# The last row of a graph attention stage: residual and rectified aggregate added by TensorE in a PSUM bank

### What does this kernel compute?

```
def _gat_conv(x, W, att_src, att_dst, b, src, dst):
    h = (x @ W).reshape(n, HEADS, HID)
    ...
    msg = h[src] * alpha[:, :, None]
    out = jax.ops.segment_sum(msg, dst, num_segments=n)
    return out.reshape(n, HEADS * HID) + b
...
h = jax.nn.elu(_gat_conv(h, W2, att_src2, att_dst2, b2, src, dst))
...
x = _layernorm(x + h, axis=-1)      # (x - mean) / sqrt(var + 1e-5)
```

### Which lines change?

TensorE, through the identity matrix, adds `x3` and `above` of each tile into a PSUM bank `base`, four 128x256 float32 products a pair, ahead of the sums of the pair two further on. VectorE then forms `y = min(ex, 1) + base` in one pass. The constant -1 is left out: the normalization removes any constant of a row. `v` and its semaphore go; `ex` and `above` are free when `added` is counted, `x3` when `laid` is. The lags of `ys`, `weights`, `stds` and `outs` grow by one half step each.

```diff
-        ex, above, v = ([ph.sb(f"{k}{s}", row) for s in range(R)] for k in ("ex", "above", "v"))
+        ex, above = ([ph.sb(f"{k}{s}", row) for s in range(R)] for k in ("ex", "above"))
         pg = ph.ps("pg", [P, GT, BANK])
+        base = [ph.ps(f"base{s}", row) for s in range(R)]
...
                 def load_x3(t):
-                    need(sp, added, t, back=R)
+                    need(sp, laid, t, back=R)
                     load(sp, x3s, x3, in_x3, t, 0)
...
-                in_turn(pe, [(1, 0, sums)])
+                def bases(t):
+                    s = t.slot(R)
+                    need(pe, exped, t)
+                    landed(pe, in_x3, t, 16)
+                    need(pe, added, t, back=R)
+                    for j in range(GT):
+                        pe.matmul(base[s][:, j, :], g["ident"][:], x3[s][:, j, :], start=True, stop=False)
+                        last = pe.matmul(base[s][:, j, :], g["ident"][:], above[s][:, j, :], start=False, stop=True)
+                    last.then_inc(laid, 1)
+
+                in_turn(pe, [(5, 0, bases), (1, 0, sums)])
...
                     need(act, joined, t)
-                    need(act, lifted, t, back=R)
+                    need(act, added, t, back=R)
...
-                in_turn(act, [(14, 0, outs), (7, 0, stds), (4, 0, elus)])
+                in_turn(act, [(15, 0, outs), (8, 0, stds), (4, 0, elus)])
...
                 def ys(t):
                     s, r = t.slot(R), t.slot(RG)
-                    need(dve, exped, t)
-                    dve.scalar_tensor_tensor(v[s][:], ex[s][:], 1.0, above[s][:], ALU.min, ALU.add).then_inc(lifted, 1)
-                    yield
-                    need(dve, lifted, t)
-                    landed(dve, in_x3, t, 16)
+                    need(dve, laid, t)
                     need(dve, made, t, back=RG)
-                    dve.scalar_tensor_tensor(y[r][:], v[s][:], -1.0, x3[s][:], ALU.add, ALU.add).then_inc(added, 1)
+                    dve.scalar_tensor_tensor(y[r][:], ex[s][:], 1.0, base[s][:], ALU.min, ALU.add).then_inc(added, 1)
...
-                in_turn(dve, [(9, 0, weights), (5, 0, ys), (3, 0, joins), (2, 0, carries), (0, 0, hots)], steps, links=(3, 0), rounds=3)
+                in_turn(dve, [(10, 0, weights), (6, 0, ys), (3, 0, joins), (2, 0, carries), (0, 0, hots)], steps, links=(3, 0), rounds=3)
```

More of the change, by code:

```diff
@@ L2801, in last_gat_phase @@
         own = [ph.sb(f"own{s}", [P, GT, HEADS]) for s in range(R)]
-        ex, above, v = ([ph.sb(f"{k}{s}", row) for s in range(R)] for k in ("ex", "above", "v"))
+        ex, above = ([ph.sb(f"{k}{s}", row) for s in range(R)] for k in ("ex", "above"))
         pg = ph.ps("pg", [P, GT, BANK])
+        base = [ph.ps(f"base{s}", row) for s in range(R)]
         got = ph.ring("got", RG)
         in_lo = ph.ring("in_lo", R)
-        hotted, sized, summed, carry_done, joined, exped, lifted = (
-            ph.sem(n) for n in ("hotted", "sized", "summed", "carry_done", "joined", "exped", "lifted"))
+        hotted, sized, summed, carry_done, joined, exped, laid = (
+            ph.sem(n) for n in ("hotted", "sized", "summed", "carry_done", "joined", "exped", "laid"))
         ps = tiled(g["p2"], NQ)
```

### Where does the old version spend its time?

One profiled execution on the slowest core, in us unless ns is written; L12 is line 12 of the kernel. 1 busy time (PEld: TensorE's weight loads), 2 busy tenths in 40 slices (PEclk: granted clock), 3 DMA queues, 4 the chain that ended last, 5 costly groups with the idle time before them and its releaser, 6 DMA issues. The chain is left out here.

```text
span 6556.9 us, 110833 instructions
## 1 busy us (share of the span) xinstructions
PE 4933.0 (75%) x24742; PEld 3960.3 (60%) x24742; DVE 4777.7 (73%) x16418; ACT 3220.5 (49%) x6941; POOL 3389.3 (52%) x3190
## 2 busy tenths in 40 slices
PE   2978869959998999797877899998959992003443
PEld 2514447847777888776655688888747771002343
DVE  5797768857886687597656787884568955458997
ACT  0007867746664355155666444441635535572554
POOL 0067777767774720264333322224715547774777
PEclk6559989979998899699999999996979985555555
DMA  2005679524444676286666555654746655563555
GB/s 63 1 4 182 200 145 159 179 89 139 142 135 125 206 242 226 64 249 199 198 181 176 195 197 193 200 188 135 206 130 189 185 158 167 145 183 113 184 182 156
DMA packets 695419, 1050.70 MB, mean 160 GB/s; under 512 B 233386, under 2 KB 293245, under 8 KB 695072
## 3 DMA queue, kind: packets, MB, share of 16 engines
q1 hardware_dynamic: 561760, 786.19, 38.8%
q0 software_dynamic: 133312, 261.08, 15.5%
HBM read 627.62 MB, written 420.63 MB: 160 GB/s over the span
## 5 line engine op out<-in xcount | busy, mean ns | idle before, releaser
L968 POOL DMA_INDIRECT rows<-t_p,srcpos x396 | 452.1, 1142 | 421.2 <-POOLq L140 181.3
L968 POOL DMA_INDIRECT rows<-t_z,srcpos x198 | 224.1, 1132 | 557.6 <-PE pa L2495 449.8
L1917 POOL DMA_INDIRECT got<-t_scores,srcpos x396 | 424.5, 1072 | 124.0 <-issue 123.7
L2861 PE MATMUL pg<-rows,hot 128*128 128x256 f32 x396 | 236.9, 702 | 303.1 <-DVE ag L2909 290.7
L968 POOL DMA_INDIRECT rows<-t_x,srcpos x198 | 198.2, 1001 | 484.2 <-POOLq L140 383.5
L968 POOL DMA_INDIRECT rows<-t_xz,srcpos x198 | 201.5, 1018 | 358.6 <-PE pa L2323 280.0
L1951 PE MATMUL bank<-ident,cols 128*99 128x128 f32 x36 | 6.4, 346 | 463.7 <-DVE cols L2014 463.7
L673 POOL DMA_INDIRECT nodelo<-t_holes,rankx x198 | 205.9, 1040 | 276.5 <-DMA t_holes<-holesT 216.5
L1011 DVE SCALAR_TENSOR_TENSOR aT<-aT,wside 128x2 f32<-128x2 f32 x1584 | 272.9, 214 | 57.3 <-ACT aT L1756 10.5
L1933 PE MATMUL bank<-bytile,hot 128*128 128x8 f32 x1188 | 254.4, 361 | 49.1 <-DVE hot L1988 49.1
L2861 PEld LDWEIGHTS pg<-rows,hot 128*128 128x128 f32 x396 | 103.8, 322 | 309.1 <-issue 255.1
(11 more groups left out here) (578 smaller groups left out, 17741.8 us busy)
## 6 DMA issues: line engine op xcount, KB each, us to landing
t_x<-x SPq DMA_DIRECT2D x198, 256.0 KB
t_p<-p SPq DMA_DIRECT2D x198, 256.0 KB
phi<-t_p SPq DMA_DIRECT2D x198, 256.0 KB
plo<-t_p SPq DMA_DIRECT2D x198, 256.0 KB
slotb<-t_slotrow SPq DMA_DIRECT2D x66, 576.0 KB, 4.1
t_x<-x1s SPq DMA_DIRECT2D x99, 256.0 KB
t_xz<-x1s SPq DMA_DIRECT2D x99, 256.0 KB
xs<-t_x SPq DMA_DIRECT2D x99, 256.0 KB
```

Source lines behind the costliest of these rows:

```text
L968: pool.indirect_dma_start(out[:, j, :], None, table, bass.IndirectOffsetOnAxis(idx[:, m * GT + j:m * GT + j + 1], 0), bounds_check=table.s ...
L1917: pool.indirect_dma_start(got[:, t, :], None, src, bass.IndirectOffsetOnAxis(g["srcpos"][:, t:t + 1], 0), bounds_check=P * NQ - 1, oob_is_ ...
L2861: pe.matmul(pg[:, j, 0:D], hot[s][:, j, :], rows[r][:, j, :], start=True, stop=True)
```

### What were the times without the change?

| what | value |
|---|---|
| runs | 6567.19, 6568.35, 6548.34 us; median 6567.19 us |
| profiled execution: its own time | 6558.64 us |
| profiled execution: span | 6556.9 us |
| mean granted TensorE clock, whole span | 0.819 of full |
| PE / DVE / ACT / POOL busy, whole span | 75% / 73% / 49% / 52% |
| first and last start of `y` (L2930) | 5978.0 and 6532.7 us |

### What was expected?

The prediction took GpSimd's queue to bound the last stage: 6567 us, minus 0 for the removed VectorE pass, plus 6 for filling and draining, gave 6573 us, range 6545 to 6640.

### What happened to the run time?

Run time stayed within half a per cent, down by 0.42%.

| | before | changed |
|---|---|---|
| median of 8 runs | 6561.73 us | 6531.34 us |
| lowest to highest | 6548.34 to 6568.35 us | 6527.02 to 6540.40 us |
| ratio, 95% interval | | 0.9958, 0.9947 to 0.9968 |
| profiled execution: time, span | 6558.64, 6556.9 us | 6527.02, 6525.3 us |
| first gather to end of last scatter of the stage | 586.2 us | 565.0 us |

The changed kernel is faster by 0.42%, 30 us. Timed again beside another series of the kernel before, it was faster by 0.22% (0.9978, 0.9969 to 0.9987). Traces tell the stage apart from the rest: its length fell by 21.2 us, and by 20.3 us in the second trace of the changed kernel, 0.32% of the time. The other 10 us between the two profiled executions lie in stages that the diff doesn't touch: the first gather of the last stage starts at 5961.84 us before and at 5951.38 us after.

A forecast was written before the change was run, and what follows sets the result against it.

The forecast's parts named there:

- GpSimd sets the pace: Last stage: GpSimd waits only for its own issue gaps, 570.7 us for 99 pairs of tiles, 5.76 us a pair.
- The removed VectorE pass is off the path: Last stage: the pass forming v, 66.7 us or 0.67 us a pair, leaves VectorE but was counted as 0 us.
- Less work on VectorE might stretch GpSimd's instructions less: Last stage, smaller faster case: 0.2 us a pair would give 20 us; faster by over 0.3% had chance 0.14.
- VectorE stands close behind: Last stage: VectorE, behind GpSimd, was busy for 95.26 of 100 us before the change.
- TensorE overfull at clock 0.50: Last stage: four added products make TensorE 6.6 to 7.6 us a pair; at full clock 3.3 to 3.8 us would fit.
- The clock staying at 0.50: Last stage, TensorE: strongest slower case, 80 us more, 6650 us; slower by over 0.3% had chance 0.37.
- What is left of slow spells: Last stage: slow spells of TensorE's clock remain after it rises, mostly absorbed by the nine gather buffers; no size given.
- Filling and draining cost 3 us each: Ends of the last stage: the row forms half a step later and waits for the bank, 6 us in all.

### Why the prediction missed

The gain came from GpSimd's own instructions. The changed kernel gathers and scatters with the same 396 indirect DMAs in the same order, and they take 422.4 us in place of 452.9 us, because fewer of them start while VectorE runs a pass with two inputs in SBUF; such a start is held until the pass ends. The change had taken two of five such passes a pair of tiles away. The stage became 21 us shorter, from 586.2 to 565.0 us.

- **GpSimd sets the pace, at 5.76 us a pair of tiles.** Right. Between the first scatter and the last gather, 89 pairs, it took 5.79 us a pair before and 5.49 after, with GpSimd waiting for nothing else in that stretch in either. After the change TensorE, VectorE and ScalarE stand so close behind that the chain that ended last runs through all four.
- **The removed VectorE pass is off the path, so it counts 0 us.** This is the step that failed. The engine that ends last was named rightly, but the lengths of its instructions were taken as its own: 1188 and 1100 ns a piece, where the same instructions take 980 to 1000 ns when VectorE is idle at the end of the stage. The excess, 57 us over 1.0 us an instruction in all, was in the rows that the sum used. With both tiles `v` and `above` moved to PSUM and all else left, GpSimd's work fell by 43.5 us. With the pass left out and the other operands left in SBUF, it fell by 3.4 us. In the changed kernel with a pass put back, the time was 15.6 us longer if that pass read two SBUF tiles than if it read one and a PSUM bank.
- **Less work on VectorE might stretch GpSimd's instructions less, 20 us at 0.2 us a pair.** It was named as a side case, on the side that got a chance of 0.14; the shorter instructions are the main case, and 0.30 us a pair. But it is not the amount of work: VectorE at 80 us of 100 in place of 95, with four passes on two SBUF tiles a pair instead of five, took 0.07% off the time, no clear difference (0.9984 to 1.0002). It is what the passes read, and where they lie against the GpSimd queue.
- **VectorE stands close behind.** Right, and it was needed to see the size. With the operands moved to PSUM and the load kept, the stage gained 7.2 us of the 43.5 us of GpSimd work that was saved, as GpSimd then waited 55.3 us for finished rows. With the lighter load alone it gained 3.4 us. With both, nothing added to TensorE and the residual row left out, it gained 43.4 us. Each removes one of two limits that stand at nearly the same height, so their gains don't add: they open each other.
- **TensorE overfull at clock 0.50, out of which it rises when full.** Right as a forecast: granted 0.82 to 0.86 in three stretches of 100 us after 0.50, busy for 72 to 74 us of 100, about 4.0 us a pair. (The forecast had 3.3 to 3.8 us at full clock; for its 3.8 us for the four products at clock 0.50 it gave no working.) The clock staying at 0.50, the way to 6650 us, did not come.
- **What is left of slow spells is mostly absorbed by the nine gather buffers.** Open in part. Without the products and the half step of lag the same VectorE work let the stage end 22 to 23 us sooner, 542.8 us against 565.0 and 565.9 us. Of the 22.2 us, 12.7 lie where GpSimd never waits, in instructions that are held more often: 79 of them start well within a two-input pass where that kernel has 10. That VectorE's waits for TensorE shift its passes into GpSimd's starts is my reading, and it was not tried: VectorE waited 27.5 us for the sums and 9.9 us for the bank in one trace of the changed kernel, but 14.7 and 4.7 us in the other, with the same stage length; the kernel without the products waited 2.4 us for the sums. Whether the products, the clock's slow spells or the lag cost the 22 us stays open.
- **Filling and draining cost 3 us each.** About right: the fill grew from 39.7 to 42.2 us and the drain from 31.3 to 34.3 us, 5.5 us in all.

So the sum should have read: 89 pairs at 0.30 us less, 26.7 us, and 5.5 us more at the two ends, 21 us off. That would have been about 6546 us for the 6573 us forecast. The measured 6531 us lies below the range, which ended at 6545 us, for two more reasons: the three runs that it started from have a median 5.5 us above that of all eight (6567.19 and 6561.73 us), and about 9 us of the timed 30 us lie outside the stage, unexplained (the other series timed 12 us in all).

The Trainium skill, "SBUF — State Buffer", section "Who interferes with whom", has VectorE and GpSimd share a port pair, and a VectorE instruction with two SBUF inputs contend with a GpSimd instruction that reads SBUF. The traces agree: 1.30 us against 1.01 us under passes that differ in one operand's place. The same section infers that `tensor_tensor` does not stall descriptor generation. Here GpSimd's DMA instructions were held under it, as 42 starts under `m` (plo times own, a `tensor_tensor` pass) took a mean of 1.25 us in the changed kernel, so for these indirect DMAs the measurement decides; whether the reading of the indices or the making of the descriptors was held, no run here tells.

### What carries over to other kernels?

When GpSimd's DMA queue sets the end, compare its instructions with their length while VectorE is idle; here the excess was time that VectorE's two-input SBUF passes took from it, and it comes back by letting one of the two inputs lie in PSUM, written there by an engine that writes it anyway. Before counting a saving, look at how close the next engine stands: here the operands' place alone gave 7 us and the lighter load alone 3 us of stage time, and both together 43 us. The route through TensorE that was taken to get there, its products and the later lag together, cost 22 us of it back.

### What did the runs show of the hardware?

The hold follows a narrow rule. In all eight traces a GpSimd indirect DMA instruction that starts under a VectorE pass with two SBUF inputs lasts the longer of 1.0 us and the rest of that pass plus 0.88 us: 917 of 928 starts follow it to within 0.04 us, with those in the first 0.03 us of a pass left out, some of which are held and some not. `TENSOR_TENSOR` and `SCALAR_TENSOR_TENSOR` hold alike (`rows` 1.38 us, `v` 1.31 us as means before). Passes with one SBUF input and one in PSUM do not (`y` from the bank 1.01 to 1.03 us, `ag` 1.01 to 1.03 us), nor does the statistics pass (1.01 to 1.03 us). A two-input pass that begins 0.10 to 0.85 us after the instruction does not stretch it either (917 such cases, mean 1.02 us, 3 of them over 1.045 us), so what counts is which pass runs as the instruction starts.

The small `TENSOR_SCALAR` passes that build the one-hot matrices, with one tile operand and their output in SBUF, hold GpSimd as well, but they last only 0.28 us, so little of it is seen. In all traces 109 instructions start with 0.13 to 0.24 us of such a pass left; each lasts that rest plus 0.88 to 0.91 us, 1.01 to 1.12 us. In the kernel without the products, for instance (the line of the passes covers two of them):

```profile
6247.23 0.47 DVE L2898 TENSOR_SCALAR hot<-iota,slot 128x128 f32<-128x128 f32 x2
6247.53 1.09 POOL L968 DMA_INDIRECT rows<-t_p,srcpos  x1 [0.30 <-issue]
```
